# Splitting the experts' weights during the latent heads, and loading the halves in the mixture

## The edit

During the latent heads SyncE loads the weights in 64 pieces of 323 columns, one a step; ScalarE rounds a piece, GpSimd subtracts, and SyncE stores both halves in scratch arrays in DRAM. The blank rows now leave from the second piece buffer. In the mixture the halves are loaded ready for use, the shared expert's from SyncE's queue and the others' from ScalarE's, 16 experts at once. The splits in the mixture go, the eviction of y moves from VectorE to ScalarE, the jobs start one norm step earlier, the gate's product comes before the up product, and the scatters of sorted rows are spread differently over the positions.

```diff
         def _(sp):
-            clear_rows(sp, m, blank, sem("blank_in"), sem("rows_cleared"))
+            clear_rows(sp, m, w_raw[:, 1, 0:ROW], blank_in, rows_cleared)
+            def step(at):
+                if s := at(0):
+                    b, j = s
+                    g = b * PAIRS + j
+                    wait(sp, piece_low, g - 1)
+                    sp.dma_start(w_raw[:, j % 2, :], m.io["experts"][:, ds(b * (PAIRS * PIECE) + j * PIECE, PIECE)]
+                                 ).then_inc(piece_in[j % 2], 16)
+                if s := at(1):
...
+                    sp.wait_ge(piece_low, g + 1)
+                    for q, (src, stored) in enumerate(((w_high, high_stored), (w_low, low_stored))):
+                        sp.dma_start(m.io["expert_split"][q][:, ds(b * (PAIRS * PIECE) + j * PIECE, PIECE)], src[:, :]
+                                     ).then_inc(stored, 16)
+            lagged_steps(sp, NSEQ, PAIRS, 1, step)
...
 # ScalarE, at the end of its step of the latent heads
+                if s := at(1):
+                    b, j = s
+                    g = b * PAIRS + j
+                    act.wait_ge(piece_in[j % 2], b * (16 * PAIRS // 2) + 16 * (j // 2 + 1))
+                    wait(act, high_stored, g * 16)
+                    act.sem_inc(pause, 1)
+                    wait(act, piece_low, g)
+                    act.copy(w_high[:, :].bitcast(F32R), w_raw[:, j % 2, :]).then_inc(piece_high, 1)
 # GpSimd, at the end of its step
+                if s := at(1):
+                    b, j = s
+                    g = b * PAIRS + j
+                    pool.wait_ge(piece_high, g + 1)
+                    wait(pool, low_stored, g * 16)
+                    pool.tensor_tensor(w_low[:, :].bitcast(F32R), w_raw[:, j % 2, :], w_high[:, :], ALU.subtract).then_inc(piece_low, 1)
...
 # mixture
-    LSHIFT, LADD, LSTAT, LNORM, LJOB = 1, 2, 3, 4, 5
+    LSHIFT, LADD, LSTAT, LNORM, LJOB = 1, 2, 3, 4, 4
...
+        def load_weights(eng, k):
+            a, z = ((NE, NE + 1), (0, NE))[k]
+            base = 0
+            for (name, width), dst in zip(WIDTHS, (loads[0:2], loads[2:4], None)):
+                at, src = slice(a * width, z * width), slice(base + a * width, base + z * width)
+                for q in range(2):
+                    if dst:
+                        eng.dma_start(dst[q][:, at], m.io["expert_split"][q][:, src]).then_inc(w_in[k], 16)
+                    else:
+                        rows = slice(q * (P // 2), (q + 1) * (P // 2))
+                        eng.dma_start(loads[4][rows, at], m.io["expert_split"][q][rows, src]).then_inc(w_in[k], 16)
+                base += (NE + 1) * width
...
-                if pos == NT - 2 * LSTAT:
-                    for n in range(TOPK * 2 * rows_of(PARTS[0]) // T):
-                        scatter(0, n)
-                if pos == first_tile[0]:
+                for q, n in scatters(pos):
+                    scatter(q, n)
+                if pos == first_tile[0] + LY:
...
 # ScalarE
-                for u in range(1, UNITS):
-                    if pos == unit_position(u):
-                        unit_high(u)
+                if job := at(pos, LY):
+                    i, r = job[0], job[0] % ADDS
+                    act.wait_ge(down_done, i + 1)
...
+                        act.copy(y[:, r, :], y_ps[:, 0:D]).then_inc(y_out, 1)
...
 # VectorE
-                if job := at(pos, LY):
...
-                        dve.tensor_copy(y[:, r, :], y_ps[:, 0:D]).then_inc(y_out, 1)
...
-                for u in range(1, UNITS):
-                    if pos == unit_position(u):
-                        unit_low(u)
...
 # TensorE
                     if i == NT:
-                        pe.wait_ge(w_low, UNITS)
+                        pe.wait_ge(w_in[1], 16 * 6)
```

More of the change, by code:

```diff
@@ L587, in latent_heads @@
         y = sb("y0", [P, 2, 2, 2 * T], F32R)
-        blank = sb("blank", [P, ROW])
+        w_raw = sb("expert_raw", [P, 2, PIECE])
+        w_high, w_low = sb("expert_high", [P, PIECE]), sb("expert_low", [P, PIECE])
         q_ps, y_ps, o_ps = bank("q_ps"), bank("y_ps"), bank("o_ps")
@@ L600, in latent_heads @@
         pause = sem("pause0")
+        piece_in, piece_high, piece_low = [sem("piece_in0"), sem("piece_in1")], sem("piece_high"), sem("piece_low")
+        high_stored, low_stored = sem("high_stored"), sem("low_stored")
+        blank_in, rows_cleared = sem("blank_in"), sem("rows_cleared")
         block = ctx.enter_context(nc.Block())
@@ L607, in _ @@
         def _(sp):
-            clear_rows(sp, m, blank, sem("blank_in"), sem("rows_cleared"))
+            clear_rows(sp, m, w_raw[:, 1, 0:ROW], blank_in, rows_cleared)
[14 more added lines that the diff above has]
+            lagged_steps(sp, NSEQ, PAIRS, 1, step)
+            sp.wait_ge(high_stored, 16 * NSEQ * PAIRS)
+            sp.wait_ge(low_stored, 16 * NSEQ * PAIRS)
         @block.tensor
@@ L835 @@
 UPW = KT * 2 * HE
-UNITS = 1 + NE // 2
+WIDTHS = (("up", KT * 2 * HE), ("down", D), ("rest", D))
+PIECE = (NE + 1) * sum(w for n, w in WIDTHS) // (NSEQ * HEADS0 // 2)
 def rows_of(part):
@@ L917, in bank @@
             return ctx.enter_context(nc.psum_tensor(name, [P, 512], F32))
[L919 to L925, removed]
+        names = [(n, w, q) for n, w in WIDTHS[:2] for q in ("high", "low")] + [("rest", D, "both")]
+        weights = [sb(f"{n}_{q}_w", [P, (NE + 1) * w], F32R) for n, w, q in names]
+        loads = [w[:, :].bitcast(F32) for w in weights]
+        up, down, rest = weights[0:2], weights[2:4], weights[4]
         count = sb("count", [P, COUNT])
@@ L972, in mixture @@
         load_ps = [small_ps[:, 2 * a * NE:(2 * a + 1) * NE] for a, z in PARTS]
-        w_in = [sem(f"w_in{u}") for u in range(UNITS)]
+        w_in = [sem("w_in_shared"), sem("w_in_routed")]
         small_in, count_ready, gate_ready, cleared = sem("m_small"), sem("count_ready"), sem("gate_ready"), sem("pads_cleared")
-        up_high, up_low, rest_high, w_low = sem("up_high"), sem("up_low"), sem("rest_high"), sem("w_low")
         gap, moments, rstd_ready, shift_ready = (sem("n1_gap"), [sem("n1_moments_b"), sem("n1_moments_x")],
@@ L1004, in row_out, with scatters @@
                 eng.wait_ge(y_added[i % ADDS], 16 * ((i - NT) // ADDS + 1))
[L1006 to L1011, removed]
+        def load_weights(eng, k):
[10 more added lines that the diff above has]
+                base += (NE + 1) * width
         def routing_position(q):
             return 2 * PARTS[q][1]
+        def scatters(pos):
+            turns = [p for p in range(routing_position(0) + 1, NT, 2)]
+            if pos in turns:
+                each = TOPK * 2 * (PARTS[0][1] - PARTS[0][0]) // len(turns)
+                k = turns.index(pos)
+                return [(0, n) for n in range(k * each, (k + 1) * each)]
+            every = TOPK * 2 * (PARTS[1][1] - PARTS[1][0])
+            early = every // 4
+            if pos == NT + LY - 1:
+                return [(1, n) for n in range(early)]
+            n = early + pos - first_tile[0] - 1
+            return [(1, n)] if early <= n < every else []
         def parts_tail(pos):
@@ L1037, in _ @@
                 sp.dma_start(dst, m.io[name]).then_inc(small_in, 16)
-            for u in range(UNITS):
-                for dst, name, width in ((up_raw, "up", UPW), (down_raw, "down", D), (rest_raw, "rest", D)):
-                    sp.dma_start(dst[:, unit(u, width)], m.io[name][:, unit(u, width)]).then_inc(w_in[u], 16)
+            load_weights(sp, 0)
             def store_shared(i, b, t):
@@ L1134, in _ @@
                     norm_step(LJOB + pos // 2)
-                if pos == NT - 2 * LSTAT:
-                    for n in range(TOPK * 2 * rows_of(PARTS[0]) // T):
-                        scatter(0, n)
-                if pos == first_tile[0]:
+                for q, n in scatters(pos):
+                    scatter(q, n)
+                if pos == first_tile[0] + LY:
                     for i in range(NT - ADDS, NT):
                         row_out(pool, i)
-                for q in range(1, len(PARTS)):
-                    if 0 <= (n := pos - first_tile[q - 1]) < TOPK * 2 * rows_of(PARTS[q]) // T:
-                        scatter(q, n)
                 if (job := at(pos, LY)) and job[1] == "tile":
@@ L1152, in _ @@
         def _(act):
[L1153 to L1159, removed]
             def norm_step(k):
@@ L1179, in _ @@
                     act.copy(gate[:, 0, :], g_raw[:, :]).then_inc(gate_ready, 1)
-                    unit_high(0)
                 norm_step(k)
+                if k == 0:
+                    load_weights(act, 1)
             for pos in POSITIONS:
@@ L1189, in _ @@
                     act.copy(xt[:, r, 0, :], xt_ps[r][:, 0:D]).then_inc(x_high, 1)
+                if job := at(pos, LY):
+                    i, r = job[0], job[0] % ADDS
+                    act.wait_ge(down_done, i + 1)
+                    if i >= ADDS:
+                        row_out(act, i - ADDS)
```

(20 more changed lines are left out.)

## What the kernel has to compute

```python
x = x + layernorm(L0_attn(layernorm(x)))   # latent attention, 16 heads, causal
x = x + layernorm(L0_ffn(layernorm(x)))    # mixture of 16 experts and a shared one, top 4
x = x + layernorm(L1_attn(layernorm(x)))
x = x + layernorm(L1_ffn(layernorm(x)))

# L0_ffn
scores = sigmoid(x @ gate_w.T) + gate_b
weights, indices = top_k(scores, 4); weights = weights / weights.sum(-1)
shared = (silu(x @ w1_shared) * (x @ w3_shared)) @ w2_shared
h3 = silu((x @ w1_routed[e]) * (x @ w3_routed[e]))          # for each expert e
out = shared + sum_e(prob[e] * (h3 @ w2_routed[e]))
```

## Where the time went without the edit

| what | value |
|---|---|
| median of 3 runs | 1284.7 us (1284.65 to 1285.23) |
| the profiled execution's own time | 1287.34 us |
| its span | 1286.0 us |
| TensorE matmul busy | 990.4 us (77%) |
| VectorE busy | 949.0 us (74%) |
| ScalarE busy | 659.6 us (51%) |
| GpSimd busy | 635.7 us (49%) |
| moved by DMA | 101.99 MB |

### Profiler output for the unedited kernel

The page is one execution under the profiler, slowest core; times in us unless marked ns, Lnnn a source line. Parts: engine busy times, 40 slices in busy tenths (PEclk is TensorE's granted clock), DMA queues, the critical chain, the costliest instruction groups (busy, mean ns, idle before and its releaser), DMA issues. The chain is left out here.

```text
span 1286.0 us, 23538 instructions
## 1 busy us (share of the span) xinstructions
PE 990.4 (77%) x6698; PEld 838.4 (65%) x6698; DVE 949.0 (74%) x2801; ACT 659.6 (51%) x1703; POOL 635.7 (49%) x596
## 2 busy tenths in 40 slices
PE   3489999999999947655878987883494587785895
PEld 2379999999999947544766776662383344443684
DVE  4789999999999957996766777774555367753465
ACT  5357776776777745552444444442430255545453
POOL 5567777777777735285887555564300001111022
PEclk9679999999999986676999998997596577866897
DMA  5096000000000035133666665554163232200101
GB/s 221 5 302 179 1 0 0 0 0 0 0 0 0 1 123 231 38 106 118 133 130 117 101 125 92 100 89 83 51 238 123 64 83 71 86 17 27 52 17 49
DMA packets 83368, 101.99 MB, mean 79 GB/s; under 512 B 9925, under 2 KB 73176, under 8 KB 82904
## 3 DMA queue, kind: packets, MB, share of 16 engines
q1 hardware_dynamic: 66680, 80.00, 19.9%
q0 software_dynamic: 16608, 21.01, 10.3%
HBM read 51.47 MB, written 49.22 MB: 78 GB/s over the span
## 5 line engine op out<-in xcount | busy, mean ns | idle before, releaser
L1119 POOL DMA_INDIRECT sums<-y,token_ids x94 | 146.5, 1559 | 83.4 <-DVE y L1376 61.8
L739 POOL TENSOR_TENSOR probs<-probs,inv 128x256 f32<-128x256 f32 (+1 forms) x128 | 125.9, 1002 | 101.0 <-DVE inv L767 101.0
L1418 PE MATMUL up_ps<-up_high_w,xt 128*128 (+1 forms) x440 | 143.2, 369 | 23.3 <-issue 19.6
L818 DVE TENSOR_TENSOR qpart<-qb,trig 64x512 f32<-64x512 f32 x128 | 135.1, 1055 | 7.7 <-ACT qb L685 4.9
L291 POOL TENSOR_TENSOR r_rstd<-r_ve,minus_half 128x2 f32<-128x2 f32 x24 | 16.7, 698 | 240.5 <-DVE r_ve L279 240.5
L1418 PEld LDWEIGHTS up_ps<-up_high_w,xt 128*128 128x128 f32 x440 | 86.9, 205 | 44.4 <-issue 40.6
L723 ACT ACTIVATE probs<-probs,neg 128x128 f32<-128x128 f32 (+1 forms) x256 | 113.9, 460 | 3.6 <-DVE neg L788 3.6
L1826 PE MATMUL ws_ps<-k_stack,q_stack 50*128 50x256 f32 x256 | 70.6, 401 | 57.5 <-DVE wtop L1918 24.9
L1489 PE MATMUL y_ps<-down_high_w,ht 128*128 (+1 forms) x220 | 71.6, 344 | 52.9 <-DVE y L1372 27.9
L1918 DVE TENSOR_REDUCE wtop<-ws_ps 128x2 f32<-128x512 f32 x128 | 83.2, 687 | 35.6 <-PE ws_ps L1826 35.0
L1899 ACT ACTIVATE wprobs<-wst_ps 128x1024 f32<-128x1024 f32 x64 | 65.4, 1024 | 73.7 <-PE wst_ps L1851 73.6
(11 more groups left out here) (246 smaller groups left out, 3569.3 us busy)
## 6 DMA issues: line engine op xcount, KB each, us to landing
sorted<-blank SPq DMA_DIRECT2D x2, 6227.5 KB, 25.7
shared_space<-sorted SPq DMA_DIRECT2D x94, 132.5 KB, 2.4
qk_scratch<-wqk SPq DMA_DIRECT2D x16, 512.0 KB, 3.3
q_stack<-qk_scratch SPq DMA_DIRECT2D x96, 64.0 KB
k_stack<-qk_scratch SPq DMA_DIRECT2D x96, 64.0 KB
up_raw<-in_up SPq DMA_DIRECT2D x8, 704.0 KB, 9.1
sums<-blank SPq DMA_DIRECT2D x2, 1152.0 KB, 26.6
codes<-in_codes SPq DMA_DIRECT2D x1, 2304.0 KB, 8.5
```

The costliest lines, as they stand in the source:

```text
L739: ins = pool.tensor_tensor(probs[:, j % 4, :, cols], probs[:, j % 4, :, cols], inv[:, j % 4, t:4:2].rearrange("p (u o) -> p u o", o=1).to_ ...
L818: ins = dve.tensor_tensor(qpart[a:a + 64, :].rearrange("p (u t) -> p u t", u=2), qb[z:z + 64, r, :].rearrange("p (u t) -> p u t", u=2), w[ ...
L1119: pool.indirect_dma_start(m.io["sums"][q][j % 2], bass.IndirectOffsetOnAxis(ids[:, tile_number(i) % 8:tile_number(i) % 8 + 1], 0), y[:, i ...
L1418: mm = pe.matmul(out, xt[:, r, part, kt * P:(kt + 1) * P], weights(of, kt), start=kt == 0 and (part, of) == (0, 0), stop=last and kt == KT ...
```

## Measured

The edit cost 7.6% of the run time.

The changed kernel took 1383.41 us (median of 4 runs, 1380.49 to 1386.33) against 1284.97 us for the kernel before: 98.4 us slower, a ratio of the mean times of 1.0756 with a 95% interval of 1.072 to 1.0792.

The account below looks back on a forecast made before the run. The prediction took TensorE and VectorE to set the latent heads' pace. It summed 1284.7 + 52 (stall) + 13 (contention) - 32 (mixture) = 1317.7 us, and predicted 1317 us, between 1292 and 1340.

Parts of the forecast that it names:

- The stall at the start of the heads: First full step of the latent heads: ScalarE, then all engines, wait for the first piece behind the blank rows, about +52 us.
- The longer steps: Each latent-head step: GpSimd's subtraction, some 0.8 us, fits its 1.5 us slack; contention 0.2 us a step, +13 us in all.
- The gain of 20 us ahead of the first routed tile: Mixture before the first routed tile: splits leave VectorE and ScalarE, y's eviction moves to ScalarE, about 20 us given back.
- The gain in the routed tiles: Routed tiles of the mixture: 12 us given back by the splits leaving and the eviction of y moving to ScalarE.
- The sign: Whole kernel: the change makes it slower, chance 0.87; faster 0.10, within 0.2% 0.03.

## Afterwards

### Why the prediction failed on the size

- **Main cause.** The change put three separate costs into the path that sets the end, and a gain of about 25 us does not cover them. ScalarE's first rounding of a weight piece stood behind the burst of blank rows and held ScalarE, and soon all engines, still for 56.8 us. GpSimd's subtraction lengthened VectorE's rotation and with it each of the 64 steps, 33 us in all. The 17.8 MB of weights loaded at once on ScalarE's queue delayed the small inputs of the mixture, whose first tile started 30 us later relative to the stage's start. Spreading the blank rows over the steps alone gave 1334.0 us, issuing the big loads late alone 1349.2 us, subtracting one column in 323 alone 1340.9 us (36.5 of these 42.5 us in the heads, the rest in the mixture, where the low halves were then zeros), against 1383.4 us; all three together gave 1259.9 us, and before the change it was 1285.0 us. That they add (126.2 us singly, 123.5 together) shows that these are the causes and that they do not hide one another.

- **The stall at the start of the heads: right.** It was forecast at 52 us, from the end of the first bias addition and the end of the blank rows' transfers in the trace before, and measured at 57. The burst took 3 us longer, and the piece came 2.8 us after its issue.

- **The longer steps: right mechanism, wrong size.** The prediction held that the subtraction fits into GpSimd's 1.5 us of slack a step, and priced its contention with VectorE at 0.2 us a step, 13 us in all; it cost 33 us (435.0 against 401.9 us from the first steps to the mixture's start). The step that failed was to take GpSimd's slack as what shelters the subtraction. VectorE was the engine without slack, 49.1 of 50 us busy, and GpSimd's slack was the very time in which VectorE ran its second rotation of a step alone: 0.69 us before, 1.14 us with the subtraction beside it, while the first kept its 1.47 us. The 128 rotations grew from 135.1 to 161.8 us, 26.7 us; the write of v (eight times, 3.4 to 7.8 us) and the negated maxima (64 times, 23.4 to 26.6 us) make most of the rest. The trace before held the size: two rotations took 2.37 us beside GpSimd's work and 1.39 us without it, half a microsecond each, and the 0.2 us a step was not worked out from them. The subtraction itself took 1.02 us and not the 0.8 estimated. With one column subtracted the step was back at 6.02 us, so ScalarE's rounding and the transfers cost the steps nothing that shows. The Trainium skill, "SBUF — State Buffer", section "Who interferes with whom", says that a VectorE instruction with two inputs in SBUF contends with a GpSimd instruction that reads SBUF. The trace agrees for the rotation and the write of v, both with two SBUF inputs (0.69 to 1.14 us and 0.43 to 0.98 us beside the subtraction). VectorE's operations that read PSUM never ran beside the subtraction, so their unchanged times say nothing of it.

- **The start of the mixture: not in the sum at all.** The prediction counted what left VectorE and ScalarE and gave the new loads no price, although they are 1.8 times the bytes, come from another queue and are issued ahead of the inputs that the first tile waits for. The small inputs and the shared expert's weights landed 18 to 48 us after their issue, and VectorE waited 41.3 us for one of 128 KB; issued after them, the same loads let it land in 2.3 us. The Trainium skill, "DMA: Bandwidth & Descriptors", section "Queues, rings and completion order", says that a DMA engine takes turns between its queues packet by packet. The trace agrees: a 16 KB input of 128 rows landed 17.9 us after its issue, and the 128 rows of 45 KB on the other queue took 16.5 us. The next three inputs, of 128 rows each, landed after 28.8, 33.5 and 40.3 us, and the next three big loads, of 128 rows each, after 29.5, 34.3 and 40.0. The profile counts one packet for each of these rows, and with turns by the packet loads of equal row counts end together, whatever their bytes.

- **The gain of 20 us ahead of the first routed tile: it did not come.** It was forecast from 27.9 us that TensorE had waited for VectorE's y, taken as time to be had. From the first shared split to the first routed pick the stage took 106.5 us before and 108.5 after. VectorE was freed: in the shared tiles after the first routing it is busy 12.5 of 33 us, against 34.6 of 37. The wait for VectorE went, and TensorE became the busiest engine: 28.1 of 33 us at a granted clock of 0.67, against 27.0 of 37 at 0.78, in the mean between its two levels of 1.2 and 2.4 GHz (0.5 and 1.0) both times. From the first tile behind the first routing to the first routed pick 7.6 us were gained (63.0 to 55.4 us); the tiles ahead of it and the first routing lost 9.6 (43.5 to 53.1 us). There the time from the first split to the ninth was 35.8 us and not 27.2, at a granted clock of 0.69 (622 to 646 us) against 0.84 (499 to 517 us). Whether the lower clock alone kept the gain away was not tried. With the loads issued late alone, the mixture's start to the first routed pick took 128.2 us, as before the change (128.1).

- **The gain in the routed tiles: there, and twice as large.** Forecast were 12 us, measured 24.4 (288.1 to 263.7 us from the first pick to the last addition). GpSimd's waits for y fell from 57.7 to 38.5 us and TensorE's from 20.1 to 9.9 once ScalarE evicted y. The eviction and the earlier scatters moved together, so this attribution is argued from waits and not shown.

- **The sum.** Forecast: 52 + 13 - 32 = +33 us. By the traces: 57 + 33 + 30 + 2 - 24 - 3 = +95 us of span, and +98.4 us by the medians. The sign held. The missing term (30), the mis-sized contention (20) and the gain that did not come (22) are 72 us, and the longer stall adds 5; the larger gain in the routed tiles (12) and 3 us behind them, for which nothing was forecast, take back 15.

### What to carry to other kernels

Before work is moved to an engine with slack, ask which engine beside it has none and what that one runs during the slack, and take the price from two rows of the same instruction, with and without the neighbour busy. An in-order engine on the critical path that is given a wait on a DMA waits for everything its issuer waits for; look for the last wait ahead of that issue. A big load put ahead of small inputs, even on another queue, can delay them by its whole length, as here (16.5 and 17.9 us), so issue first what the next instruction needs.

### What was not expected of the hardware

- A 16 KB load took 17.9 us and an 8 KB one 28.8 us while 17.8 MB moved on the other queue; when the big loads were issued later they took 1.8 us each. What they had in common with the big loads that landed beside them was the number of rows, not the bytes.
- The same rotation took 1.47 us beside GpSimd's product, 0.69 us alone and 1.15 us beside a GpSimd subtraction of 0.90 us. A subtraction of one column (0.34 us), which ended as it began, left it at 0.69 us.
- With the pieces loaded and stored at about 80 GB/s through the heads, the steps were 6.02 us as soon as the subtraction was small.
